# Pruned attention and the mixture after it: half 1 enters later, half 0 leaves sooner, two experts share the opening steps

## The edit

In the pruned attention the transposes of half 1 move from step 1 to step 3 on TensorE and its query projection from step 2 to step 4, in other banks; the first transposes of probabilities wait for half 0's queries only. Half 0's output product and its statistics move to step 16 and its normalisation becomes a stage of its own at step 19. GpSimd splits the first weights of the third network inside the pipeline, in two stages at steps 16 and 17, and adds the output bias at step 9 instead of 3. In the third network the first four steps become half 0 of experts 0 and 1, then half 1 of both; half 1's transposes move into the second step, and the loads of expert 2's second weights move behind the combine weights.

```diff
-                if gamma:
+                if gamma or gated:
                     self.order[0:4] = [(0, 0), (1, 0), (0, 1), (1, 1)]
...
                     load_first(3)
+                if not f.gamma and not f.gated:
                     load_second(2)
...
                 if f.gamma:
                     load_first(3)
+                if f.gamma or f.gated:
                     load_second(2)
...
+                def high_gates(it, n):
+
+                    pool.wait_ge(w_in_loaded, 16)
+                    pool.sem_inc(w_in_loaded, -16)
+                    pool.wait_ge(w_in_free[0], 1)
+                    pool.sem_inc(w_in_free[0], -1)
+                    pool.tensor_scalar(w_hi[:, 0, gate_columns], w_in[:, gate_columns], 1.0, None, ALU.mult)\
+                        .then_inc(st.sem, st.one())
+
+                def low_gates(it, n):
+                    pool.wait_ge(st.sem, st.n)
+                    pool.tensor_tensor(w_lo[:, 0, gate_columns], w_in[:, gate_columns], w_hi[:, 0, gate_columns],
+                                       ALU.subtract).then_inc(st.sem, st.one())
+                    pool.wait_ge(st.sem, st.n)
+                    pool.sem_inc(w_in_ready[0], 1)
+                    pool.sem_inc(w_loaded_free, 1)
...
-                    pipelined(pool, [(spread_queries_keys, batches, 0), (add_bias, (0,), 3),
-                                     (widen, range(UNITS), 4),
-                                     (spread_values, batches[0::2], 6), (spread_values, batches[1::2], 4)],
+                    pipelined(pool, [(spread_queries_keys, batches, 0), (add_bias, (0,), 9),
+                                     (widen, range(UNITS), 4), (high_gates, (0,), 16), (low_gates, (0,), 17),
+                                     (spread_values, batches[0::2], 6), (spread_values, batches[1::2], 4),
+                                     (lambda it, n: inverse_roots((0,)), (0,), 18)],
...
-            split_weights(ffn2, 0)
-            inverse_roots()
+            split_weights(ffn2, 1)
+            inverse_roots((1,))
...
-                    pipelined(act, [(exps, range(UNITS), 1), (lambda it, n: take_state(1, 7), (0,), 1),
+                    pipelined(act, [(exps, range(UNITS), 1), (lambda it, n: take_state(1, 5), (0,), 3),
...
                 def turn_rest(it, n):
-                    if prune:
-                        keep_busy(7, 5)
-                    transpose_half(1, xn, 7)
+                    pe.wait_ge(values_copied, 4)
+                    transpose_half(1, xn, 5)
...
-                        pe.wait_ge(queries_ready, 2 * prune + 2)
+                        pe.wait_ge(queries_ready, 2 * prune + (1 if prune else 2))
...
-                    pipelined(pe, [(scores, range(UNITS), 0), (turn_rest, (0,), 1), (rest_queries, (0,), 2),
+                    pipelined(pe, [(scores, range(UNITS), 0), (turn_rest, (0,), 3), (rest_queries, (0,), 4),
                                    (turn_kept, last, 4), (turn, range(UNITS), 2),
-                                   (column_sums, range(UNITS), 2), (first_output, (0,), 17),
+                                   (column_sums, range(UNITS), 2), (first_output, (0,), 16),
...
-                    if s == 1 and not f.gamma:
-                        if not f.gated:
-                            keep_busy(6, 8)
+                    if s == 1 and not f.gamma and not f.gated:
+                        keep_busy(6, 8)
                         transpose_half(1, source, f.entry_bank(1))
-                    if s < 2 and not f.gamma:
-                        keep_busy(0 if f.gated and s == 0 else 6, ((16, 7), (3, 9))[f.gated][s])
+                    if s < 2 and not f.gamma and (s == 0 or not f.gated):
+                        keep_busy(0 if f.gated else 6, (16, 7)[s] if not f.gated else 3)
...
+                        if f.gated and (s, fc) == (1, 1):
+                            transpose_half(1, source, f.entry_bank(1))
...
                     norm_stats(0, x, 1e-5)
-                    if prune:
-                        norm_apply(0, x, xn, norm_tok_ready)
...
-                                    (rest_norm, (0,), 0), (first_values, (0,), 1), (rest_queries, (0,), 2),
+                                    (rest_norm, (0,), 1), (first_values, (0,), 0), (rest_queries, (0,), 4),
                                     (copy_second, range(UNITS), 2),
-                                    (keep_values, last, 4), (first_output, (0,), 19), (scale_kept, last, 5),
+                                    (keep_values, last, 4), (first_norm, (0,), 19), (first_output, (0,), 16),
+                                    (scale_kept, last, 5),
```

More of the change, by code:

```diff
@@ L806, in beta_columns @@
                     pool.sem_inc(consts_pe, 1)
+                gate_columns = slice(0, ffn2.in_columns())
+                def high_gates(it, n):
[12 more added lines that the diff above has]
+                    pool.sem_inc(w_loaded_free, 1)
                 def add_bias(it, n):
@@ L885, in scale @@
                         .then_inc(scaled_ready, 1)
-                if not f.gamma:
+                if not f.gamma and not f.gated:
                     split_weights(f, 1)
@@ L1403, in rest_queries @@
                         pe.sem_inc(feat_ready, -1)
-                    project(w("wq2" if prune else "wq0"), xnT, 6, (1,))
+                    project(w("wq2" if prune else "wq0"), xnT, 4 if prune else 6, (1,))
                 slots = 2 if prune else 3
@@ L1476, in column_sums @@
                         pe.wait_ge(values_copied, 4)
+                    elif n == 4:
+                        pe.wait_ge(queries_ready, 2 * prune + 2)
                     elif n % 4 == 0 and n >= 8:
@@ L2069, in copy_queries @@
                 dve.sem_inc(projected, -1)
-                dve.tensor_scalar(qT[:, half * 512:(half + 1) * 512], bank[6 + half][:, :],
+                dve.tensor_scalar(qT[:, half * 512:(half + 1) * 512], bank[6 - half if prune else 6 + half][:, :],
                                   col("bq2" if prune else "bq0"), SC0, ALU.add, ALU.mult)\
```

## The program it belongs to

```python
def _pruned_attention(q, k, v):                      # 16 heads of 8 features
    scores = softmax(einsum('bhqd,bhkd->bhqk', q, k) / sqrt(D_K))
    col_sum = sum(scores, axis=2)
    _, idx = top_k(col_sum, int(S * 0.9))            # keep 90% of the keys
    mask = zeros.at[..., idx].set(1.0)
    return einsum('bhqk,bhkd->bhqd', scores * mask[:, :, None, :], v)

x = x + pruned_attention(layernorm(x), ctx, ctx) @ Wo.T + bo
xf = layernorm(x)                                    # third network: 8 experts, width 512
scores = softmax(xf @ router_w.T)                    # top 2 of 8, renormalised
for wg, wu, wd, w in experts:
    out += w[:, None] * ((silu(xf @ wg) * (xf @ wu)) @ wd)
x = x + out
```

## The kernel as it stood

| | |
|---|---|
| median of 3 runs | 779.91 us (774.3 to 782.99) |
| profiled execution | 780.78 us, span 779.1 us |
| mean granted clock of TensorE | 0.985 |
| TensorE, matmul | 723.9 us busy, 93% |
| VectorE | 520.3 us, 67% |
| ScalarE | 458.7 us, 59% |
| GpSimd | 419.5 us, 54% |

### One profiled run, no edit

How to read it: one execution, slowest core, us unless ns; L and a number is a source line. 1 busy time by engine, 2 the same in 40 slices (tenths; PEclk the granted TensorE clock), 3 DMA queues, 4 the chain that set the end, 5 groups by cost and what they waited for, 6 DMA issues and landing times. The chain is left out here.

```text
span 779.1 us, 14669 instructions
## 1 busy us (share of the span) xinstructions
PE 723.9 (93%) x5099; PEld 586.2 (75%) x5099; DVE 520.3 (67%) x1380; ACT 458.7 (59%) x1388; POOL 419.5 (54%) x414
## 2 busy tenths in 40 slices
PE   6989999998899999898979999989889999999896
PEld 3657987776788878776878788756668888888796
DVE  6888666676766666576756676658866466656666
ACT  3993556675877777563135676469924456656322
POOL 6875157774767543433223677466342378787311
PEclk9999999999999999899999999979999999999999
DMA  8004032210000000000003345000010232210000
GB/s 292 2 2 150 1 124 88 88 55 1 2 1 2 8 1 1 1 2 1 8 29 132 122 155 167 24 2 2 2 42 28 98 106 70 74 62 1 1 1 28
DMA packets 16361, 38.47 MB, mean 49 GB/s; under 512 B 1896, under 2 KB 6272, under 8 KB 16032
## 3 DMA queue, kind: packets, MB, share of 16 engines
q1 hardware_dynamic: 16288, 37.53, 14.3%
HBM read 36.87 MB, written 0.66 MB: 48 GB/s over the span
## 5 line engine op out<-in xcount | busy, mean ns | idle before, releaser
L1347 PE MATMUL banks<-input_hi,weights_in_lo 128*128 128x512 f32 x296 | 120.4, 407 | 5.2 <-PEq L1748 3.0
L1347 PE MATMUL banks<-input_lo,weights_in_hi 128*128 128x512 f32 x296 | 115.9, 391 | 0.0
L1347 PE MATMUL banks<-input_hi,weights_in_hi 128*128 128x512 f32 x296 | 115.7, 391 | 0.0
L1058 ACT ACTIVATE probabilities<-banks,neg_max 128x128 f32<-128x128 f32 x256 | 91.1, 470 | 12.6 <-DVE neg_max L2116 12.6
L877 POOL TENSOR_TENSOR hidden_lo<-hidden,hidden_hi 128x512 fp32r<-128x512 f32 x50 | 64.5, 1295 | 38.2 <-ACT hidden L1217 34.9
L725 POOL TENSOR_TENSOR rstd<-var_eps,neg_half 128x4 f32<-128x4 f32 x23 | 23.7, 1032 | 98.2 <-POOLq L724 78.6
L1058 ACT ACTIVATION_READ_ACCUMULATOR probabilities<-banks,neg_max 128x1 f32 x256 | 73.2, 311 | 0.0
L884 POOL TENSOR_TENSOR hidden<-hidden,scratch 128x512 f32<-128x512 f32 x48 | 62.1, 1293 | 19.7 <-ACT hidden L1203 17.2
L1347 PEld LDWEIGHTS banks<-input_hi,weights_in_lo 128*128 128x128 f32 x296 | 55.8, 189 | 19.6 <-issue 4.4
L1347 PE MATMUL banks<-hidden_hi,weights_out_lo 128*128 128x512 f32 x164 | 67.9, 414 | 1.5 <-POOL weights_out_lo L867 1.2
L1203 ACT ACTIVATE hidden<-banks 128x512 f32<-128x512 f32 x64 | 38.2, 598 | 51.8 <-PE banks L1347 51.6
(11 more groups left out here) (298 smaller groups left out, 1836.1 us busy)
## 6 DMA issues: line engine op xcount, KB each, us to landing
scratch<-cw_rows SPq DMA_DIRECT2D x25, 512.0 KB, 3.8
weights_out<-w_in SPq DMA_DIRECT2D x17, 256.0 KB, 2.8
weights_in<-w_in SPq DMA_DIRECT2D x8, 512.0 KB, 3.7
weights_in<-w_in SPq DMA_DIRECT2D x9, 256.0 KB, 2.7
weights_in<-w_in SPq DMA_DIRECT2D x16, 128.0 KB, 2.2
weights_out<-w_in SPq DMA_DIRECT2D x16, 128.0 KB, 2.1
wq<-w_in SPq DMA_DIRECT2D x1, 1024.0 KB, 5.2
wo<-w_in SPq DMA_DIRECT2D x1, 1024.0 KB, 7.4
```

The costliest lines, as they stand in the source:

```text
L1058: act.activation(prob[:, n // 2 % 2, h, :], b8(n % (2 if prune else 3))[:, i, :], ACT.Exp, bias=neg_max8[:, n % 4, i:i + 1], accum_out=z[: ...
L1347: return pe.matmul(o, l, rh, start=start, stop=stop, **kw)
```

## Measured

The edit hardly moved the run time (-0.36%).

The changed kernel takes 775.66 us (median of 20 runs, 773.79 to 778.97) against 779.89 us (20 runs, 774.3 to 782.99). The ratio of the runs is 0.9964, with a 95% interval of 0.9947 to 0.998: between 1.6 and 4.1 us faster, and 2.8 us at the ratio itself. The quotient of the two medians is 0.9946, a little outside that interval, so the 4.2 us between the medians are at the upper end of what the runs support. The profiled execution took 773.79 us, with a span of 772.0 us and a mean granted clock of 0.993; it is the fastest of the 20, so the two traces (779.1 and 772.0 us) lie further apart than the medians.

The account below looks back on a forecast made before the run. ScalarE was taken to set the pace in the pruned attention, with gaps at its two ends. The terms -4 - 1.4 - 2.4 + 0.7 + 1.3 gave -5.8 us, from 779.9 to 774.1; predicted 774.3 us, range 767.5 to 780.5.

Parts of the forecast that it names:

- Start of the attention: Start of the pruned attention: first transposes wait for half 0's queries alone; of 5.1 us, slow clock keeps part: -4 us.
- End of the attention: End of the pruned attention: early normalisation returns 2.3 us, half 0's moved output product costs about 0.9: -1.4 us.
- Third network: Between the third network's first two steps: expert 1's half 0 replaces fillers and a wait, -2.4 us; entry copies +0.7.
- wait for half 1's entry copies: Third network: half 1's entry copies sit ahead of the second step's activations, estimated at +0.7 us.
- Late second weights: Third network: expert 2's second weights wait for step 2's output; ScalarE rounds them ahead of step 4's activations: +1.3 us.
- The sum: Whole kernel: -4 - 1.4 - 2.4 + 0.7 + 1.3 = -5.8 us, from 779.9 to 774.1.

## Afterwards

### Why the prediction was right, and where its terms were off

The prediction was 774.3 us, from a sum of -5.8 us; the change gave 775.66 us against 779.89, with a ratio of 0.9964. The direction and the range were right and the size was too large. The main cause of the gain lies at the two ends of the pruned attention: there the change takes away waits between ScalarE, VectorE and TensorE, and with them time at half clock, 3.5 us at the start and 1.4 at the end in the two traces. With half 1's entry alone put back the kernel took 778.59 us (ratio to before 0.999, interval 0.9969 to 1.0011), with half 0's output alone put back 778.63 us (0.9999, 0.9983 to 1.0015): with either of them missing the gain is gone or nearly so. The second interval lies clear of the changed kernel's (0.9947 to 0.998) and the first does not quite; it is clear of that of the kernel with the third network's old order of steps put back, which was timed beside it and keeps both ends. That one took 775.09 us (0.9936, 0.9912 to 0.996), so the order gave nothing that the times show.

- **Start of the attention, forecast -4 us: right in its mechanism, somewhat too large.** The forecast was that the first transposes would no longer wait for half 1's queries, and that the clock would fall nevertheless and keep a part. From the first exponentials of unit 0 to those of unit 2 it took 11.02 us before and 7.55 after, -3.5. With the old entry put back it took 9.83 us, so the gain is 2.3 to 3.5 us, by how much of the old wait falls into slow clock. The clock's part was as foreseen: TensorE idle for 4.23 us, then eight filler matmuls in 2.08 us (1.16 at full clock). With 16 fillers, products whose results nothing reads, in the idle time the clock stayed at 1.00 and the distance shrank to 5.98 us, 1.57 less. The Trainium skill, "TensorE: Matmul & The Clock Gate", section "What's actually happening", says that the throttled state is the default and that activity releases it; these runs agree, as the clock fell with TensorE idle and did not with fillers in the same place.
- **End of the attention, forecast +2.3 us won and 0.9 lost: the net was right in the traces by luck, as both terms were mis-sized by 1.1 us and the two errors cancelled.** From the exponentials of unit 15, the last, to the third network's first product it took 18.82 us before and 17.41 after, the forecast -1.4. The cost was 1.96 us (the last values start 12.64 us after those exponentials instead of 10.68): the forecast counted the output product on TensorE and left out VectorE's addition and statistics, which stand ahead of a reciprocal that TensorE then waits 0.78 us for. The gain was 3.37 us (8.14 to 4.77 from the last values to the first product): 2.3 of it is the earlier read, and the other 1.1 is clock, since the output product of half 1 took 1.96 us before and 1.16 after, and the six filler matmuls behind it 1.49 us and 0.83. With the old output put back TensorE stood idle for 3.02 us there and that product took 2.07 us. In the kernel before, TensorE's timeline shows the idle time and the slow work behind it:

```profile
577.75 0.63 PE L1358 MATMUL banks<-identity,xn_tok 128*128 128x128 f32 x4 [2.42 <-PEq L1356]
578.63 1.96 PE L1347 MATMUL banks<-square_weights,att_feat 128*128 128x128 f32 x8 [0.25 <-DVE att_feat L2165]
580.38 1.49 PE L1347 MATMUL banks<-identity 128*128 128x128 f32 x6
```

- **Third network, forecast 2.4 us won where fillers stood between the first two steps, and 0.7 lost to a wait for half 1's entry copies: right.** From its first product to the router product it took 14.29 us before and 12.45 after, 1.84 less. With the old order put back it took 13.91, as there the first product ran at full clock (0.47 us, against 0.77 in the kernel before). The forecast wait for the entry copies is there, 0.65 us.
- **Late second weights, forecast +1.3 us: right, slightly small.** TensorE waits 1.24 us in step 4 for ScalarE, which rounds these weights first, where there was no wait; behind the router product the changed kernel takes 1.67 us more (95.52 against 93.85). With that rounding moved behind two activations it took 94.46. So the 1.5 to 1.8 us that the new order saves were paid back at step 4, as a new wait behind a load that the order itself had delayed.
- **The sum, -5.8 us: too large, and most of all in the -4 us of the start.** The parts add up to -5.3 us in the one pair of traces, in which the old start was caught in the slower of its two traces (granted clock 0.53 over 510 to 520 us) and the changed kernel in the fastest of its 20 executions. The sum took the kernel before's one trace for its usual state. Traces of the same code at the start gave 9.83 us as well as 11.02. The medians differ by 4.2 us, and the interval holds 1.6 to 4.1. "TensorE: Matmul & The Clock Gate" of the Trainium skill, section "What's actually happening", says of the slow matmuls at the start of a kernel that their number varies from run to run of one kernel. In the traces the stretch varies too: the changed start took 7.54 to 8.00 us in one trace each of four kernels that share its code, with 0.66 to 0.86 of the clock granted over 510 to 520 us.

What stays open: with the old entry put back, 1.6 us more were lost at the other end of the attention, where the last values took 3.36 us instead of 1.95. That stretch had the changed kernel's code and waits. It is a fall of the clock (0.83 over 570 to 580 us); why it came in that trace and in none of the five traces with the new entry and the new output was not shown. By the ratios the two parts cost 2.0 and 2.7 us when they are put back one at a time, together more than the 2.8 us that the whole change gains, so they do not simply add up, and the times do not share the gain out between them. The kernel before has only one trace, so the share of its clock in the usual run is bounded by the intervals and not read. GpSimd's earlier split of the third network's first weights was put back in no run. In the traces it is no part of the gain at the end of the attention: before, that split ended at 573.5 us, 8 us ahead of the first product. It serves the new order: the split for expert 1 ended at 589.4 us before and ends at 570.0 now, and that expert's first product now starts at 581.9.

### What to carry to other kernels

A wait that TensorE sits out can cost twice: its own length, and the work behind it at half clock (4.23 us idle, then 2.08 us for eight matmuls that take 1.16 at full clock). Where such a wait can't be removed, fillers that end before it does return the second part (16 took 1.57 us off the stretch), and ones that run past it lose it again (30 put 1.0 us on). When the order of steps is changed, look for the buffer whose release it moves: the next load into it, and what stands in order behind that load, can take the gain back. A term that comes from a stretch with a lowered clock should be sized from more than one trace, or given as a range.

### What was not expected of the hardware

- The clock also fell after shorter waits than the 4.23 us of the start. With half 1's old entry put back, after idle times of 1.94 and 0.38 us with four transposes between them, the scores still ran at full speed at 509.74 us (0.50 us for two); the two projections behind them took 1.57 us instead of 1.12, and after another 0.96 us idle the eight fillers took 2.08 us instead of 1.16. After a single 3.02 us, with half 0's old output put back, the next four transposes took 1.09 us instead of 0.66.
- Stretches with identical code differ by as much as the parts of this change. From the start to the first exponentials of the pruned attention eight traces took 506.2 to 509.2 us. Seven of them show granted clocks down to 0.78 in single 10 us windows between 310 and 330 us, and three show 0.83 between 390 and 400 us; whether these falls make up the 3 us was not shown.
